# One edge step per unit, edge rows sent by GpSimd, three sets of projections, synthesis one period later

**Trace summary.** The page is one execution under the profiler, slowest core; times in us unless marked ns, Lnnn a source line. Parts: engine busy times, 40 slices in busy tenths (PEclk is TensorE's granted clock), DMA queues, the critical chain, the costliest instruction groups (busy, mean ns, idle before and its releaser), DMA issues.

```text
span 2335.8 us, 85429 instructions
## 1 busy us (share of the span) xinstructions
PE 2320.3 (99%) x33980; PEld 2243.5 (96%) x33980; DVE 1750.4 (75%) x2920; ACT 1829.1 (78%) x3938; POOL 284.8 (12%) x1051
## 2 busy tenths in 40 slices
PE   9999999999999999999999999999999999999998
PEld 8999999999999999999999999999999999999997
DVE  5777777777777777777777777777777777777766
ACT  5778777877787788778877877787788778877876
POOL 1111111111111111111111111111111111111110
PEclk9999999999999999999999999999999999999998
DMA  3545454454644645454454644645445454644643
GB/s 128 216 185 193 181 206 168 184 220 164 241 167 164 225 183 194 179 199 178 183 211 164 245 164 164 238 170 203 182 187 190 179 203 175 234 164 164 244 164 123
DMA packets 107208, 439.41 MB, mean 188 GB/s; under 512 B 6801, under 2 KB 8081, under 8 KB 106898
## 3 DMA queue, kind: packets, MB, share of 16 engines
q1 hardware_dynamic: 106144, 434.16, 49.4%
q10 hardware_dynamic: 754, 0.28, 0.0%
HBM read 217.33 MB, written 217.06 MB: 186 GB/s over the span
## 4 chain that ended last, share of the span: by engine, by line
PE 98%; DVE 0%; ACT 0%; issue 0%; DMA 0%; ACTq 0%; DVEq 0%
PE proj_ps L436 31%; PE coefs_ps L382 30%; PE synth_ps L465 11%; PE synth_ps L477 10%; PE synth_ps L488 6%; PE synth_ps L479 3%; PE proj_ps L446 2%; PE synth_ps L467 2%; PE synth_ps L490 2%; DMA edge_sb<-edge_m 0%; DVE x_sb L676 0%; ACT proj_hi L571 0%; ACT stack_sb L601 0%; ACT stack_sb L589 0%; DVE coefs_sb L650 0%
## 5 line engine op out<-in xcount | busy, mean ns | idle before, releaser
L382 PEld LDWEIGHTS coefs_ps<-analysis_sb,x_sb 64*128 64x128 f32 x13200 | 991.8, 188 | 49.9 <-issue 3.2
L382 PE MATMUL coefs_ps<-analysis_sb,x_sb 64*128 64x84 f32 x13200 | 1020.9, 267 | 3.5 <-DVE coefs_sb L645 2.1
L650 DVE TENSOR_TENSOR coefs_sb<-coefs_ps,scale_sb 128x552 f32<-128x552 f32 x825 | 604.6, 733 | 462.1 <-PE coefs_ps L382 461.2
L436 PE MATMUL proj_ps<-w_sb,coefs_sb 64*128 64x64 f32 x13248 | 887.3, 271 | 0.9 <-issue 0.9
L436 PEld LDWEIGHTS proj_ps<-w_sb,coefs_sb 64*128 64x128 f32 x13248 | 831.9, 189 | 1.0 <-issue 1.0
L656 DVE TENSOR_TENSOR proj_lo<-proj_ps,proj_hi 128x512 fp32r<-128x512 f32 x828 | 565.9, 684 | 94.9 <-ACT proj_hi L571 94.9
L571 ACT ACTIVATE proj_hi<-proj_ps 128x512 fp32r<-128x512 f32 x828 | 489.1, 591 | 186.2 <-PE proj_ps L446 169.9
L676 DVE TENSOR_TENSOR x_sb<-synth_ps,x_sb 128x512 f32<-128x512 f32 x828 | 531.7, 684 | 14.8 <-PE synth_ps L490 5.0
L589 ACT ACTIVATE stack_sb<-proj_hi 20x512 fp32r<-20x512 f32 x621 | 391.0, 630 | 174.8 <-DVE proj_lo L656 164.1
L341 POOL TENSOR_TENSOR coefs_sb<-coefs_sb 128x20 f32<-128x20 f32 x828 | 188.4, 228 | 1871.5 <-DVE coefs_sb L650 1870.8
L589 ACT ACTIVATE stack_sb<-proj_lo 20x512 fp32r<-20x512 f32 x621 | 390.6, 629 | 15.4
(11 more groups left out here) (58 smaller groups left out, 2854.5 us busy)
## 6 DMA issues: line engine op xcount, KB each, us to landing
x_sb<-x SPq DMA_DIRECT2D x182, 1152.0 KB, 11.6
out<-x_sb SPq DMA_DIRECT2D x182, 1152.0 KB, 6.5
out<-x_sb SPq DMA_DIRECT2D x1, 1280.0 KB, 4.7
x_sb<-x SPq DMA_DIRECT2D x1, 1024.0 KB, 9.0
out<-x_sb SPq DMA_DIRECT2D x2, 512.0 KB, 2.7
x_sb<-x SPq DMA_DIRECT2D x1, 768.0 KB, 5.6
x_sb<-x SPq DMA_DIRECT2D x1, 512.0 KB, 4.0
stack_sb<-bias_parts SPq DMA_DIRECT2D x12, 2.0 KB, 2.8
```

The source lines that it names most:

```text
L382: return lambda cols: nc.tensor.matmul(out[:, at:at + HALF_COLS], x_sb[half_rows[side], w, cols], analysis_sb[half_rows[side], :], start=s ...
L436: mm = nc.tensor.matmul(out_cols[:, :, p, :], coefs_of(g, p)[rows, own_cols(w)], w_sb[rows, rows].rearrange("k (h c) -> k h c", h=2), star ...
L650: nc.vector.tensor_tensor(coefs, banks[:, :, 0:PART_COLS], scale_sb[:, :, :], ALU.mult).then_inc(scaled, 1)
```

**Starting point.**

| | before |
|---|---|
| median of 3 runs | 2337.75 us (2336.05 to 2338.38) |
| profiled execution | 2337.77 us, span 2335.8 us |
| TensorE busy | 2320.3 us (99%) |
| VectorE busy | 1750.4 us (75%) |
| ScalarE busy | 1829.1 us (78%) |
| GpSimd busy | 284.8 us (12%) |
| DMA | 439.41 MB, mean 188 GB/s |

**Computes.**

```python
# x: (8, 512, 207, 64) float32
sig = x.transpose(0, 2, 3, 1).reshape(-1, T)
a, details = sig, []
for _ in range(3):
    a, d = _dwt(a)              # 8 taps, stride 2
    details.append(d)
coeffs = [a] + details[::-1]
enh = [(c.reshape(-1, D, c.shape[-1]) * w[i][None, :, None]).reshape(-1, c.shape[-1]) for i, c in enumerate(coeffs)]
rec = enh[0]
for d in enh[1:]:
    rec = _idwt(rec[:, :d.shape[-1]], d)
xr = rec.reshape(B, N, D, T).transpose(0, 3, 1, 2)
return x + xr @ proj_w.T + proj_b
```

**Patch.** Each unit has one edge step instead of two. Its stack now holds, per half, 20 rows of the high part, the same 20 rows again, 20 rows of the low part and three of bias, and its weights hold the rounded matrix, the rest of the matrix and the rounded matrix (`edge_all`). ScalarE writes the first 20 rows; GpSimd sends the second copy and the low rows by DMA, eight sends a group. The rows of the tail are first moved into one tile of 20 rows by 512, which is then split. The projections, the split tail and the stacks have three copies. The synthesis of the late unit runs one group behind, and that of the early unit two groups behind. A load or store of a slot is split into four pieces, each held until TensorE has analysed a given pair; a slot is loaded four slots ahead instead of three. TensorE's blocks are put in another order.

```diff
...
-HIGH_AT, LOW_AT = 0, QUAD
-BIAS_AT = HALO_COLS
+HIGH_AT, AGAIN_AT, LOW_AT, BIAS_AT = 0, HALO_COLS, 2 * HALO_COLS, 3 * HALO_COLS
...
+SETS = 3
+TURN_USES = GROUPS // SETS
...
-    edge[HIGH_AT:HIGH_AT + HALO_COLS, 1] = e
+    edge[AGAIN_AT:AGAIN_AT + HALO_COLS, 1] = e
...
-        edge_lo = sb("edge_lo", [2 * HALF, WINDOW], fp32r)
+        edge_rest = sb("edge_rest", [2 * HALF, WINDOW])
+        edge_all = sb("edge_all", [2 * HALF, WINDOW], fp32r)
...
-        proj_hi = [sb(f"proj_hi{w}", [WINDOW, GROUP], fp32r) for w in range(WINDOWS)]
-        proj_lo = [sb(f"proj_lo{w}", [WINDOW, GROUP], fp32r) for w in range(WINDOWS)]
+        proj_hi = [[sb(f"proj_hi{w}_{i}", [WINDOW, GROUP], fp32r) for i in range(SETS)] for w in range(WINDOWS)]
+        proj_lo = [[sb(f"proj_lo{w}_{i}", [WINDOW, GROUP], fp32r) for i in range(SETS)] for w in range(WINDOWS)]
...
-        stack_sb = [sb(f"stack_sb{u}", [2 * HALF, GROUP], fp32r) for u in range(2)]
+        tail_row = sb("tail_row", [QUAD, GROUP])
+        tail_lo = [sb(f"tail_lo{i}", [QUAD, GROUP], fp32r) for i in range(SETS)]
+        stack_sb = sb("stack_sb", [2 * HALF, 2 * SETS, GROUP], fp32r)
...
+        def stack_of(g, u):
+            return stack_sb[:, u * SETS + g % SETS, :]
 
...
+            def pieces(parts):
+
+                if len(parts) == 2:
+                    return [(dram[:, w:w + 2, :], slot[:, w:w + 2, :]) for dram, slot in parts for w in (0, 2)]
                 (dram, slot), = parts
-                return [(dram[:, 0:2, :], slot[:, 0:2, :]), (dram[:, 2:4, :], slot[:, 2:4, :])]
-
-            def load_slot(k):
-                for dram, slot in halves(slot_views(k, x_view)):
+                return [(dram[:, w, :], slot[:, w, :]) for w in range(WINDOWS)]
+
+            def await_tick(turn, tick):
+
+                pair = (turn * GROUPS + 1) * PAIRS + tick + 1
+                if turn >= 0 and pair <= TURNS * GROUPS * PAIRS:
+                    sp.wait_ge(analysed, pair)
+
+            def first_tick(k, loading):
+
+                turn, s = k // SLOTS, k % SLOTS
+                at = s * 2 * SLOT_DMAS + 4 * PAIRS + 2 + (SLOT_DMAS if loading else 0)
+                return (turn, at) if s < 2 else (turn + 1, at - GROUPS * PAIRS + QUIET)
+
+            def load_slot(k, paced=True):
+                turn, tick = first_tick(k - SLOTS, True)
+                for i, (dram, slot) in enumerate(pieces(slot_views(k, x_view))):
+                    if paced:
+                        await_tick(turn, tick + i)
                     sp.dma_start(slot, dram).then_inc(loaded[k % SLOTS], 16)
 
             def store_slot(k):
-                for dram, slot in halves(slot_views(k, out_view)):
+                turn, tick = first_tick(k, False)
+                for i, (dram, slot) in enumerate(pieces(slot_views(k, out_view))):
+                    await_tick(turn, tick + i)
...
+            sp.wait_ge(stacks_cleared, 2)
...
+            for k in range(2, SLOTS):
                 load_slot(k)
...
                 store_slot(k)
-                ahead = k + SLOTS - 1
-                if ahead < SLOTS_ALL:
-                    if k > 0:
-                        before = k - 1
-                        sp.wait_ge(stored[before % SLOTS], (before // SLOTS + 1) * 16 * SLOT_DMAS)
-                    load_slot(ahead)
+                if k + SLOTS < SLOTS_ALL:
+                    sp.wait_ge(stored[s], (turn + 1) * 16 * SLOT_DMAS)
+                    load_slot(k + SLOTS)
...
             def split_tail(turn, g):
                 pool.wait_ge(tail_hi_copied, turn * GROUPS + g + 1)
-                nc.gpsimd.tensor_tensor(tail_lo[:, :], tail_sb[:, :], tail_hi[:, :].bitcast(fp32),
+                nc.gpsimd.tensor_tensor(tail_lo[g % SETS][0:HALO_COLS, :], tail_row[0:HALO_COLS, :],
+                                        stack_of(g, LATE)[0:HALO_COLS, :].bitcast(fp32),
                                         ALU.subtract).then_inc(tail_lo_copied, 1)
+
+            def await_edge(turn, g, w):
+                pool.wait_ge(hi_copied, (turn * GROUPS + g) * WINDOWS + (PLACE[w] + 1))
+                pool.wait_ge(lo_copied, (turn * GROUPS + g) * WINDOWS + (PLACE[w] + 1))
+
+            def await_tail(turn, g):
+                pool.wait_ge(tail_lo_copied, turn * GROUPS + g + 1)
+
+            def send_edge(g, u, half, high, low):
+
+                sent = edges_sent[u][g % SETS]
+                for at, source in ((AGAIN_AT, high), (LOW_AT, low)):
+                    rows = slice(half * HALF + at, half * HALF + at + HALO_COLS)
+                    pool.dma_start(stack_of(g, u)[rows, :].bitcast(fp32),
+                                   source[0:HALO_COLS, :].bitcast(fp32)).then_inc(sent, 16)
+
+            def send_window(g, w, u, half):
+                send_edge(g, u, half, proj_hi[w][g % SETS], proj_lo[w][g % SETS])
+
+            def send_tail(g):
+                send_edge(g, LATE, 0, stack_of(g, LATE), tail_lo[g % SETS])
 
...
 
                     seam_ahead(0)
+                    await_edge(turn, g, 3)
                     seam_ahead(1)
+                    send_window(g, 2, EARLY, 0)
+                    send_window(g, 3, LATE, 1)
+                    seam_ahead(2)
                     split_tail(turn, g)
-                    seam_ahead(2)
+                    await_tail(turn, g)
+                    await_edge(turn, g, 1)
                     seam_ahead(3)
+                    send_tail(g)
+                    send_window(g, 1, EARLY, 1)
 
             for p in range(PAIRS):
...
-                    pe.wait_ge(edge_moved[3], (group + 1) * EDGE_MOVES)
+                    pe.wait_ge(tail_hi_copied, group + 1)
+                    pe.wait_ge(edge_moved[3], group + 1)
                 else:
-                    pe.wait_ge(edge_moved[2], (group + 1) * EDGE_MOVES)
-                    pe.wait_ge(edge_moved[1], (group + 1) * EDGE_MOVES)
-                for weight, stop in ((edge_lo[:, :], False), (edge_hi[:, 0, :], True)):
-                    nc.tensor.matmul(synth_ps[1][:, :], weight[half_rows[0], :], stack_sb[u][half_rows[0], :],
-                                     start=False, stop=stop, skip_group_check=True)
-                    mm = nc.tensor.matmul(synth_ps[0][:, :], weight[half_rows[1], :], stack_sb[u][half_rows[1], :],
-                                          start=False, stop=stop, skip_group_check=True)
-                mm.then_inc(synthesised, 1)
+                    pe.wait_ge(edge_moved[2], group + 1)
+                    pe.wait_ge(edge_moved[1], group + 1)
+                pe.wait_ge(edges_sent[u][g % SETS], (turn * TURN_USES + (g // SETS + 1)) * EDGE_SENDS)
+                stack = stack_of(g, u)
+                nc.tensor.matmul(synth_ps[1][:, :], edge_all[half_rows[0], :], stack[half_rows[0], :],
+                                 start=False, stop=True, skip_group_check=True)
+                nc.tensor.matmul(synth_ps[0][:, :], edge_all[half_rows[1], :], stack[half_rows[1], :],
+                                 start=False, stop=True, skip_group_check=True).then_inc(synthesised, 1)
...
                     project_tail(g)
+                    if with_early:
+                        synthesise_first(*twice, EARLY, [0], False)
                     first_ahead(1)
-                    if not start:
-                        synthesise_first(*behind, EARLY, [0, 1, 2], False)
+                    if with_early:
+                        synthesise_first(*twice, EARLY, [1, 2], False)
                     second_ahead(1)
-                    if not start:
-                        synthesise_second(*behind, EARLY)
+                    if with_early:
+                        synthesise_second(*twice, EARLY)
+                    project(turn, g, 0, [0, 1], first)
                     first_ahead(2)
-                    project(turn, g, 0, [0, 1, 2, 3], first)
+                    project(turn, g, 0, [2, 3], first)
                     second_ahead(2)
                     project(turn, g, 1, [0, 1, 2, 3], first)
-                    if start:
+                    if opening:
                         pe.wait_ge(lo_built, 2)
                         pe.wait_ge(stacks_set, 16 * STACK_DMAS)
-                    synthesise_first(turn, g, LATE, [0], first)
+                    if with_late:
+                        synthesise_first(*behind, LATE, [0], opening)
                     first_ahead(3)
-                    synthesise_first(turn, g, LATE, [1, 2], first)
+                    if with_late:
+                        synthesise_first(*behind, LATE, [1, 2], opening)
                     second_ahead(3)
-                    synthesise_second(turn, g, LATE)
+                    if with_late:
+                        synthesise_second(*behind, LATE)
+                    if not (last and g + 1 == GROUPS):
+                        project(*ahead, 2, [0, 1], False)
 
             for p in range(PAIRS):
                 analyse_first(0, 0, p, True)
```

(140 more changed lines are left out.)

32 lines of the change are left out of this document (11 added, 21 removed).

**Estimate beforehand.** The prediction took TensorE to bound the kernel. Its sum was 2338 - 95 (edge steps) + 10 (reordering) + 5 (start and end) = 2258 us, less a few us: 2252 us, range 2232 to 2320 us.

**Effect.** The kernel now needs 2.7% less time.

The kernel after takes 2274.7 us (median of 4 runs, 2271.0 to 2276.46) against 2337.22 us; the ratio is 0.973 (95% interval 0.9718 to 0.9742), 62.5 us less. The profiled execution has a span of 2272.1 us (before 2335.8), with a mean granted clock of 0.998.

The account below looks back on a forecast made before the run.

Parts of the forecast that it names:

- The edge step, 95 us: In TensorE's stream: one 0.23 us edge step less per unit, 0.46 us a group, saves about 95 us over 207 groups.
- The reordering as a cost of 10 us: TensorE's new block order: an extra block boundary or two, 0 to 0.1 us a group, costs 10 us in all.
- Paced transfers give nothing: Loads and stores held to analysed pairs: no gain, as TensorE has no wait to lose.
- GpSimd: Eight sends, tail split (about 1.27 us) and seam additions most likely fit the 10.7 us period; a send may cost 1.06 us.
- ScalarE lost 580 us and not 390: ScalarE's edge moves: it loses half of their 630 ns each, 390 us, off the path.
- Start and end, 5 us: Kernel's start and end: perhaps 5 us more, as the last three units lack analysis between them and wait for additions.
- a few of them taken off again: In the block order: a few us less if projection after synthesis starts as cheaply as analysis does.

**Why the prediction was right in direction and size, and wrong in three of its steps.**

**Main cause.** TensorE bounds the kernel, and the change takes one edge step of 0.23 us off each unit, 0.46 us a group and 95 us in all. The change lets 62.5 us of this through, and it does so because two other parts of it make room: TensorE's new block order, and transfers held away from the place where its loop jumps back. With one step left out of the kernel before and nothing else, the time was 2363.3 us, slower than the 2337 us of before. In the kernel after (2274.7 us), with the new block order taken back alone it was 2395.3 us, and with the pacing taken out alone 2341.5 us. The removed step is the source of the gain; the block order and the place of the transfers decide whether it arrives.

**The edge step, 95 us: right as work, wrong as a gain by itself.** The prediction held that only what leaves TensorE's stream counts, since TensorE was busy without a gap. But this schedule had no slack behind that busy row: with the step gone, the analyses of pairs 0 and 2 met the scaling that they wait for (0.51 instead of 0.41 us), and seven of nine groups gained 0.16 us each; the two around the jump of the loop lost 1.8 and 1.0 us.

**The reordering as a cost of 10 us: wrong.** It was priced by its extra boundaries. It is what covers the scaling: a half projection before the analyses of pairs 2 and 0. Without it, and with VectorE's early transposes kept, a group took 11.35 us instead of 10.75. What remains is one wait at pair 2, 0.11 us a group (the two blocks last 0.48 and 0.51 us where in the like place they last 0.41 and 0.47), about 22 us in all, as VectorE transposes ahead of that scaling. With the transposes put back behind that scaling this wait went, and a larger one came at pair 0: 2306.6 us.

**"Paced transfers give nothing": wrong.** Taken out alone they cost 67 us. Unpaced, a burst of transfers around the jump of the loop left TensorE idle there, for 0.71 us at one jump and for 1.28 us again 4.6 us later. With one step left out of the kernel before, TensorE was idle for 1.10 to 1.61 us at each of the twenty jumps, 27.6 us in all, and behind eleven of them ran at half clock for about 6.8 us. The prediction looked for waits in a stretch of 1000 us of the kernel before. In that stretch it has none. Around the jump near 621.8 us the kernel before has no gap over 0.16 us: its burst had ended at about 620.2 us, 1.9 us before TensorE's last matmul did. With one step left out and a shorter period, the burst ended at about 621 us, TensorE's last matmul at 622.3 us, and the next began at 623.67 us. Outside of the stretch that was read, the kernel before does have waits beside bursts, just behind its loop:
```profile
2223.09 0.55 PE L436 MATMUL proj_ps<-w_sb,coefs_sb 64*128 64x64 f32 x6 [0.94 <-issue]
```
```profile
2277.92 0.47 PE L465 MATMUL synth_ps<-proj_hi,synthesis_lo 64*128 64x512 f32 x1 [2.58 <-DVE x_sb L676]
```
With the stretches at the lower clock behind them, the three groups there last 12.21, 12.82 and 15.82 us instead of 11.1, 7.6 us in all; the kernel after has 10.7 to 10.8 us in their place. At the second wait VectorE, which TensorE waits for, had itself stood idle for 3.52 us with no wait that the profile shows. With four pieces in one burst at the paced places the time was 2276.0 us, and with paced pieces moved into the stretch of the jump 2287.8 us, so it is the place and not the spreading.

**GpSimd: right.** A send had to cost less than 1.06 us and costs 0.51; the tail split was put at 1.27 us and took 1.275 us. With all sends left out the time was 2272.3 us. For the way from issue to landing the Trainium skill (DMA: Bandwidth & Descriptors, Anatomy of one DMA) has a fit of 2.0 us plus bytes over 436 GB/s, which gives an estimate of 2.1 us for 40 KB. The trace has 2.2 us for the high rows and 3.3 us for the low ones, which follow another send; for the first the two agree. ScalarE lost 580 us and not 390, as the low rows of the tail left it too (255.4 us before); this is not in the sum.

**Start and end, 5 us: half of what they cost.** The stretch behind the last tail projection grew by 5.8 us; TensorE waits there for the additions of the unit before, 2.22, 1.48 and 1.48 us. The first tail projection came 0.6 us later. The second group took 14.8 instead of 11.1 us. In each kernel TensorE reaches its full pace 3 to 4 us after its first synthesis starts (at 29.5 us before, at 44.6 us after), and the first groups now have none. That the missing synthesis is the cause is not shown. At 43 us a projection block of sixteen matmuls still spans 1.88 us, where the kernel before has 1.04 us by 34 us. The profile's rows give a granted clock of 1.00 there, yet 1.88 us is the length of this block in a stretch at 0.51 (1.90 us, with one step left out).

The time was forecast at 2252 us and measured at 2274.7. The term that was mis-sized is the gain within the groups: 0.46 - 0.33 = 0.13 us a group are missing, 27 us over 207 groups, where 10 us had been put down and a few of them taken off again. Start and end add 5 us, and the 7.6 us that the kernel before lost behind its loop go the other way. That the forecast came this near is in part luck: without the block order or without the pacing, which it priced at a cost of 10 us and at nothing, no gain is left.

**What to carry to other kernels.**

An engine that is busy without a gap may still have its dependencies arrive just in time. Before work is taken out, list for each block how long before its start its releaser ended; where this is less than what is removed, the gain becomes a wait unless other work is put in front.
In a loop with a long body, the stretch around its jump back is a place of its own: keep bulk transfers out of it, and check again whenever the period changes, since the transfers move against it.

**What the runs showed of the hardware.**

With the transfers unpaced, TensorE's gaps stand where its loop jumps back and again 4 to 5.5 us later, at times inside a block without waits (0.71 and 1.28 us near 420 us, DMA share 1.01). With the transfers held away (share 0.11 to 0.14 there) that place has no gap, and all that is left in the kernel is six of 0.15 to 0.58 us; at the two longest the share was 0.10 and 0.11. The pages of all kernels have an "instruction" queue on the same DMA engines (kernel before: 297 packets, 4.87 MB, 16 KB each).

The times of its packets fit the gaps. With one step left out of the kernel before, one lands ahead of each of the twenty gaps' ends, and TensorE goes on 1.60 to 1.78 us after the landing, though the gaps vary from 1.10 to 1.61 us (one: packet from 518.17 to 519.16 us, TensorE from 520.87 us). With the transfers unpaced the same time is 1.62 to 1.79 us for the gaps over 0.3 us at jumps, and 1.12 to 1.63 us for those behind them. As a contrast, the kernel after with the old block order has twenty gaps over 0.3 us that end with a scaling of VectorE (between 200 and 2240 us), and there the time since the last such packet is anything from 0.02 to 8.0 us. So late instructions are the likely cause. It stays an inference: the records do not say which engine a packet is for, and no run took the jump out.

The Trainium skill (Runtime: NRT & Kernel Launch, Instruction fetch mechanics) states that "branching breaks sequential prefetch" and that a taken branch to a page outside of the window forces a DMA fetch before execution goes on. The traces agree: with one step left out of the kernel before, TensorE has a gap at all twenty jumps and none where the loop is entered or left, though bursts end as shortly before there. It also states that fetching is otherwise hidden by the rate of issue; the gap of 1.28 us, 4.6 us behind a jump and inside a block, does not fit this if it too is late instructions. Nor does one of 0.94 us in the kernel before, 2.4 us behind the place where the loop is left, beside a burst again, with a packet landing 1.36 us before its end. There the measurement decides.

Leaving 828 matmul records out of a kernel that TensorE bounds made it 26 us slower. Part of that is the clock: behind eleven of the twenty gaps TensorE was granted half its clock for about 6.8 us (0.51 from 522.5 to 529 us, behind a gap of 1.5 us), behind nine like ones it was not (a gap of 1.54 us ended at 826.53 us), and the mean clock fell from 0.997 to 0.981.
